# Two column tiles for the output and the last feed-forward product, and the shifted residual addition over all partitions

### Which function is being tuned?

```python
def shift_tokens(t):
    a, s = jnp.split(t, 2, -1)
    s = jnp.pad(s, ((0, 0), (1, 0), (0, 0)))[:, :-1]
    return jnp.concatenate([a, s], -1)

def attn_layer(x, Wqkv, qs, ksc, Wo):
    ...
    out = local_attention(q, k, v)
    out = out.transpose(0, 2, 1, 3).reshape(b, n, INNER)
    return out @ Wo

def ffn_layer(x, g, bln, W1, b1, W2, b2):
    ...
    return a * jax.nn.gelu(gate, approximate=False) @ W2 + b2

for i in range(DEPTH):
    x = attn_layer(shift_tokens(x), Wqkv[i], q_scale[i], k_scale[i], Wo[i]) + x
    x = ffn_layer(shift_tokens(x), ln_g[i], ln_b[i], W1[i], b1[i], W2[i], b2[i]) + x
```

### What was edited?

Each chunk of the output product and of the last feed-forward product is written by two matmuls with 64 columns of weights each: the lower 64 partitions of the result into columns 0 to 255 of the bank, the upper 64 into columns 1 to 256. The addition to `xk` can then take both halves in the same columns: one instruction each for column 0 (lower partitions) and column 256 (upper partitions), and one over 128 partitions for columns 1 to 255.

```diff
                 for c in range(4 * part, 4 * part + 4):
-                    last = mm(bank[:, 0:N], wo[:, c, :], o_t[:, c, :], start=(c == 0), stop=(c == 7), skip_group_check=True)
+                    for h in range(2):
+                        last = mm(bank[64 * h:64 * h + 64, h:h + N], wo[:, c, 64 * h:64 * h + 64], o_t[:, c, :],
+                                  start=(c == 0), stop=(c == 7), skip_group_check=True)
                 if part == 1:
                     last.then_inc(s_attn, 1)
...
                     m = FCH[c]
-                    last = mm(bank[:, 0:N], w2[0:m, c, :], hid[0:m, c, :], start=(c == 0), stop=(c == 2), skip_group_check=True)
+                    for h in range(2):
+                        last = mm(bank[64 * h:64 * h + 64, h:h + N], w2[0:m, c, 64 * h:64 * h + 64], hid[0:m, c, :],
+                                  start=(c == 0), stop=(c == 2), skip_group_check=True)
                 last.then_inc(s_ffo, 1)
...
+            SHIFTED = [(slice(0, 64), slice(0, 1)), (slice(64, P), slice(N, N + 1)), (slice(0, P), slice(1, N))]
+
             def add_attention(s):
                 b = batch(s)
                 bank = PB[back_of("out", 0)]
                 dve.wait_ge(s_attn, at(1, s, 0))
-                tt(xk[0:64, b, 0:N], bank[0:64, 0:N], xk[0:64, b, 0:N], ALU.add)
-                tt(xk[64:P, b, 1:N + 1], bank[64:P, 0:N], xk[64:P, b, 1:N + 1], ALU.add).then_inc(s_x1, 1)
+                for part, c in SHIFTED:
+                    last = tt(xk[part, b, c], bank[part, c], xk[part, b, c], ALU.add)
+                last.then_inc(s_x1, 1)
...
-                stt(out=xk[0:64, b, 0:N], in0=bank[0:64, 0:N], scalar=b2[0:64, :], in1=xk[0:64, b, 0:N], op0=ALU.add, op1=ALU.add)
-                stt(out=xk[64:P, b, 1:N + 1], in0=bank[64:P, 0:N], scalar=b2[64:P, :], in1=xk[64:P, b, 1:N + 1],
-                    op0=ALU.add, op1=ALU.add).then_inc(s_x2, 1)
+                for part, c in SHIFTED:
+                    last = stt(out=xk[part, b, c], in0=bank[part, c], scalar=b2[part, :], in1=xk[part, b, c], op0=ALU.add, op1=ALU.add)
+                last.then_inc(s_x2, 1)
```

### Where does the old version spend its time?

How to read it: one execution, slowest core, us unless ns; L and a number is a source line. 1 busy time by engine, 2 the same in 40 slices (tenths; PEclk the granted TensorE clock), 3 DMA queues, 4 the chain that set the end, 5 groups by cost and what they waited for, 6 DMA issues and landing times.

```text
span 1005.2 us, 36326 instructions
## 1 busy us (share of the span) xinstructions
PE 929.3 (92%) x15792; PEld 654.1 (65%) x15792; DVE 761.9 (76%) x1553; ACT 553.5 (55%) x1017; POOL 461.9 (46%) x420
## 2 busy tenths in 40 slices
PE   5766799999999999999999999999999999999974
PEld 4452367667667767767767766676776776776753
DVE  4445877897897897797888789779779878878422
ACT  1213457556656646656755665665665665566540
POOL 0005466446446536535544644653653654565100
PEclk8978999999999999999999999999999999999995
DMA  6001012301202201202201211210212111111000
GB/s 202 1 0 38 2 40 56 85 10 40 61 24 67 81 2 40 78 8 76 71 24 35 66 45 45 61 40 23 62 45 63 42 40 41 44 40 39 3 1 21
DMA packets 26893, 44.19 MB, mean 44 GB/s; under 512 B 4432, under 2 KB 15248, under 8 KB 26736
## 3 DMA queue, kind: packets, MB, share of 16 engines
q1 hardware_dynamic: 26736, 41.87, 14.6%
HBM read 18.97 MB, written 0.52 MB: 19 GB/s over the span
## 4 chain that ended last, share of the span: by engine, by line
DVE 39%; PE 38%; POOL 9%; issue 7%; ACT 5%; SPq 1%; DMA 1%; DVEq 0%; POOLq 0%; ACTq 0%
DVE rope L1040 8%; PE front L699 7%; DVE ssq L1016 7%; DVE rope_b L1044 7%; PE front L692 7%; POOL rope L1183 6%; PE back L802 5%; PE weighed L750 5%; DVE negm L1074 3%; PE back L830 3%; POOL rope L1191 3%; PE back L761 3%; DVE probs L1078 2%; DVE rn_tmp L1062 2%; DVE rn_tmp L1064 2%
## 5 line engine op out<-in xcount | busy, mean ns | idle before, releaser
L1183 POOL TENSOR_TENSOR rope<-rope,rope_b 128x512 f32<-128x512 f32 x192 | 243.1, 1272 | 161.3 <-DVE rope_b L1044 161.3
L692 PE MATMUL front<-wqkv,xk 128*128 128x512 f32 x576 | 295.8, 610 | 12.1 <-DVE rope_b L1044 11.9
L1191 POOL TENSOR_TENSOR rope<-rope,rnorm 128x512 f32<-128x512 f32 x192 | 197.0, 1053 | 82.7 <-DVE rnorm L1066 78.9
L894 ACT ACTIVATE sq<-front 128x512 f32<-128x512 f32 x192 | 114.4, 596 | 199.4 <-PE front L692 199.4
L1040 DVE TENSOR_TENSOR rope<-front,rot 128x512 f32<-128x512 f32 x192 | 131.7, 686 | 42.6 <-ACT sq L894 34.2
L699 PE MATMUL front<-ident,rope 128*128 128x128 f32 x768 | 114.9, 277 | 19.5 <-POOL rope L1191 16.3
L911 ACT COPY qk_t<-front 128x512 f32<-128x512 f32 x192 | 107.8, 588 | 45.4 <-PE front L699 45.4
L692 PEld LDWEIGHTS front<-wqkv,xk 128*128 128x128 f32 x576 | 96.4, 192 | 54.1 <-issue 30.2
L1044 DVE TENSOR_TENSOR rope_b<-front,rot 128x512 f32<-128x512 f32 x192 | 130.7, 681 | 0.0
L1016 DVE TENSOR_REDUCE ssq<-sq 128x8 f32<-128x512 f32 x192 | 127.9, 677 | 0.7
L717 PEld LDWEIGHTS scores<-qk_t 64*32 64x32 f32 x6144 | 90.0, 107 | 43.5 <-issue 43.4
(11 more groups left out here) (174 smaller groups left out, 1357.4 us busy)
## 6 DMA issues: line engine op xcount, KB each, us to landing
v_late<-v SPq DMA_DIRECT2D x48, 390.0 KB, 3.7
wqkv<-in_wqkv SPq DMA_DIRECT2D x36, 256.0 KB, 2.7
v_late<-v SPq DMA_DIRECT2D x24, 130.0 KB, 3.6
wo<-in_wo SPq DMA_DIRECT2D x6, 512.0 KB, 4.0
w<-in_w SPq DMA_DIRECT2D x6, 341.0 KB, 3.0
w<-in_w SPq DMA_DIRECT2D x6, 192.0 KB, 2.5
qk_scale<-in_qk_scale SPq DMA_DIRECT2D x6, 128.0 KB, 4.6
o_t<-in_x_nb SPq DMA_DIRECT2D x1, 512.0 KB, 3.5
```

The source lines that it names most:

```text
L692: mm(bank[:, :], xk[:, b, t * P:(t + 1) * P], wqkv[:, c * CH:(c + 1) * CH], start=True, stop=True).then_inc(s_proj, 1)
L894: fn(sq[:, n % 4, :], PF[front_of("project", n)][:, :], ACT.Square).then_inc(s_sq, 1)
L1183: tt(ch, ch, rope_b[:, n % 4, :], ALU.add).then_inc(s_radd, 1)
L1191: tt(ch3, ch3, rnorm[:, t, c * HC:(c + 1) * HC].unsqueeze(2).broadcast_to([P, HC, DH]), ALU.mult).then_inc(s_rope, 1)
```

### How fast was the old version?

| | |
|---|---|
| time, median of 3 runs | 1005.56 us (1005.15 to 1006.6) |
| the profiled execution, its own time | 1007.06 us |
| its span | 1005.2 us |
| granted TensorE clock, mean | 0.973 |
| PE busy | 929.3 us (92%) |
| PE weight loads busy | 654.1 us (65%) |
| DVE busy | 761.9 us (76%) |
| ACT busy | 553.5 us (55%) |
| POOL busy | 461.9 us (46%) |
| chain that ended last | DVE 39%, PE 38%, POOL 9%, issue 7%, ACT 5% |

### Faster or slower?

Slower: a run takes 1.5% more time than it did.

| | before | after |
|---|---|---|
| time, median | 1005.71 us (1005.15 to 1006.6, 4 runs) | 1021.58 us (1019.77 to 1022.28, 4 runs) |
| ratio, 95% interval | | 1.0154 [1.0137, 1.0172] |
| span of the profiled execution | 1005.2 us | 1018.0 us |
| granted TensorE clock, mean | 0.973 | 0.976 |
| PE busy | 929.3 us | 944.5 us |

The kernel is 15.9 us slower. The forecast, 1008 us with slower as the likeliest side, had the direction, and the time lies at the upper edge of its range, 1022 us; the forecast of +2.5 us is far too small, and why is the question of what follows.

A forecast was written before the change was run, and what follows sets the result against it. The prediction took the 24 passes as bound in turn by VectorE (projections to norms, with the attention addition) and TensorE (later, with the last feed-forward product). It summed -3 + 3 + 2.5 = +2.5 us to 1008 us, range 1001 to 1022.

The forecast's parts named there:

- slower as the likeliest side: Whole kernel: slower was given 0.51, within 0.2% 0.22, faster by over 0.2% 0.27.
- The two tiles stream side by side, at no longer stream: Every changed product on TensorE: its two 64-column tiles were expected to run together, taking no longer than the whole product.
- A change of shape costs 0.1 to 0.15 us: TensorE, between products of different tile shape: some 0.1 to 0.15 of an observed 0.15 us was put down to the change.
- The contraction (the last feed-forward product) gains one change, 3 us: Last feed-forward product, in TensorE's chain: one more change of tile shape a pass, 0.12 x 24 = 3 us.
- Of the output product's four changes a quarter gets through, 2.5 us: Output product's two parts, where VectorE leads the chain: about a quarter of four changes delays the end, 0.1 x 24 = 2.5 us.
- the forecast's own price of 0.12 us: TensorE: the cost of one change of tile shape, as used for the contraction over 24 passes.
- The additions save 0.09 to 0.15 us a pass in the chain, 2 to 3.5 us: Attention addition on VectorE: 834 ns becomes about 0.75 us, at best 0.69, saving 2 to 3.5 us over 24 passes.
- The sum: Whole kernel: additions -3, contraction +3, output product +2.5, together +2.5 us, 1008 us.
- The only slow case that was priced, column tiles that run one after the other: Changed products on TensorE: contraction +1.3 us in the chain alone, over 30 us in all; chance 0.1.

### Why the direction was right and the size was wrong

The kernel became 15.9 us slower (1005.71 to 1021.58 us). The main cause: the output product now has another tile shape (two tiles of 64 columns) than the projections on both sides of it, and the four changes of shape in a pass cost TensorE 0.18 us each on average, in a stretch in which TensorE had no idle time. That is 0.70 us a pass, 0.70 x 24 = 16.8 us. Three runs show it: with the output product and its addition alone changed, the kernel took 1.4% more than before (1022.12 against 1007.21 us); with one of its two parts in column tiles, 0.79% more (1014.64 against 1006.43 us), 0.35 us a pass instead of 0.70; and with all of the change, but the neighbouring projections in column tiles too, 0.21% more (1010.38 against 1007.21 us), though that kernel has more tile pairs than any other.

- **The two tiles stream side by side, at no longer stream.** Right. Four chunks of the output product took 1.72 us whole and 1.88 us as pairs between projections in whole tiles; between projections in column tiles they took 1.73 us. The Trainium skill, "TensorEngine Tiling (Array Packing)", section Key Properties, says that different tiles can load and multiply in parallel; the trace agrees, with 16 passes of the array over column tiles in 1.73 us where 8 whole ones took as long.
- **A change of shape costs 0.1 to 0.15 us.** Right in kind, a little small where it matters: 0.18 us on average for the output product's four. Of these 0.70 us the projection between the two parts has 0.20 (1.06 us instead of 0.86), the ones outside 0.10 each, the parts 0.14 and 0.16. The same section of the Trainium skill says that a change of tiling mode drains TensorE. The trace agrees with that rule in so far as the first weights of the output product's second part, which ran 0.43 us ahead of their product before (511.35 and 511.78 us), start together with it after (both at 516.03 us).
- **The contraction (the last feed-forward product) gains one change, 3 us.** Right in size by the trace. From its start to the projection behind the next transposes were 535.19 - 533.25 = 1.94 us, and are 539.80 - 537.77 = 2.03 us: 0.09 us, 2.2 us over 24 passes. With this product and its addition alone changed the median rose by 0.5 us (1007.69 against 1007.21 us), with an interval from -0.9 to +2.0 us, so the times themselves do not show the loss.
- **Of the output product's four changes a quarter gets through, 2.5 us.** This is the step that failed. All of it got through, 0.70 us a pass instead of 0.1. At the forecast's own price of 0.12 us four changes are 0.48 us, so most of the miss is the quarter, and the rest the price. I took the chain's word for who had time to spare: it ran over VectorE there, and I read that as slack on TensorE. A chain names the one engine that ended last, not by how much. In the 6.20 us that hold the output product and the three projections around it TensorE was busy for 6.20 us and VectorE for 6.17 us. Some of the size I could have had from the starts alone: projection, part, projection follow each other every 2.58 us, without a hole.
- **The additions save 0.09 to 0.15 us a pass in the chain, 2 to 3.5 us.** The saving was there and larger, 0.20 us on VectorE (0.87 us to 0.67 us from start to start), and it was worth almost nothing. With the additions alone changed the kernel took 0.13% less, with an interval that holds zero: VectorE came to the variance of the layer norm sooner and waited there 0.31 us for TensorE, and the chain of waits moved from VectorE (39%) to TensorE (68%) without any product changed. In the changed kernel that wait was 1.00 us:

```profile
522.58 0.16 DVE L1107 TENSOR_SCALAR var<-back 128x2 f32<-128x2 f32 x1 [1.00 <-PE back L789]
```

- **The sum.** The saving of 3 us, the contraction's 3 and the output product's 2.5 become, by the traces, about 0 + 2 + 16.8 = 19 us, a little over the 17 us that the passes grew by and the 15.9 us of the medians. That the time still lies inside the range, by 0.4 us, is luck: no term or case of the forecast leads to it. The only slow case that was priced, column tiles that run one after the other, did not happen.

What stays open: how the 0.18 us divide between emptying the array and loading the first weights without cover; no run here parts the two. Nor is it shown why a single new border costs less: 0.09 us net at the contraction, and 0.06 us net in the kernel with the projections in column tiles, where the last of them meets a whole product of the scores. In both the column tiles stand behind small tiles, so one border there is exchanged and one is new.

### What carries over to other kernels?

Price a matmul that is cut into column tiles by its neighbours: the pairs themselves were free here, the four borders of the output product cost 0.18 us each on average and a single new one 0.06 to 0.09 us, so put products of one shape side by side, or leave them all whole. When the chain of waits runs over one engine, look at the busy time of the others in that same stretch before you call their delays free; with two engines full there, a delay of TensorE reached the end whole and a saving of 0.20 us on VectorE gained almost nothing. A saving in the additions that takes TensorE out of its shape must be set against the borders it makes.

### What did the runs show of the hardware?

- In one attention addition of the changed kernel the two one-column instructions on 64 partitions out of PSUM took 142 and 162 ns as recorded and the one of 128x255 took 425 ns, 729 ns in all, but the next operation started 0.67 us after the first of them (518.43 and 519.10 us): following one another they overlap, and the two nearly empty instructions cost about 0.25 us together.
- Weights of a column tile on all 128 rows are loaded ahead as well, if the product before has the same shape. In the kernel with the projections in column tiles the loads of the output product (L781) stand 0.43 us ahead of its products, during a projection in column tiles:

```profile
512.96 0.14 PEld L781 LDWEIGHTS back<-o_t,wo 128*64 128x64 f32 x2 [0.29 <-issue]
513.39 1.44 PEld L781 LDWEIGHTS back<-o_t,wo 128*64 128x64 f32 x14 [0.28 <-issue]
```

  The Trainium skill, "TensorE: Matmul & The Clock Gate", section The mechanism, says that a load is pulled ahead of running products when its rows don't conflict or when it goes to the background weight buffer. The same section of the Trainium skill also says that loads overlap products only when the row groups differ; these loads and the products they ran beside use the same 128 rows, so here the measurement decides, and it agrees with the first sentence, if the loads went to the background buffer, which the trace does not tell.
